# Combining the picked expert rows on VectorE alone, later and in parts, and sending the row maxima from ScalarE's queue

## The edit

- GpSimd's additions and ScalarE's scaling of the picked rows of batches 2 and 3 are gone. VectorE combines all batches: two tiles ahead of step -2, and two in each of the steps -1, 0 and 1, between the maximum of the fourth bound and the joining of the blocks.
- The picked rows of batch 2 lie in the fifth group of slots of `prob`, those of batch 3 in `oT[1]`; the masks are loaded into `oT[0]`. Exponentials and a copy of the attention's output wait for the combinations that read these.
- The layer norm's factors are made in three parts (batch 1; batches 2 and 3 at the end of step 1) and no longer two. Batch 1 has them before its bias of v; GpSimd normalises batches 2 and 3 in steps 1, 2, 5 and 6, two tiles at a time.
- The maxima go in two transfers of 16 rows for each group, issued on ScalarE's queue right after its copy, and no longer in four of 8 rows on SyncE's. `m_neg` is laid out for that.

```diff
-        m_neg = sb("m_neg", [P, 2, 16], F32R, a_ctx)
+        m_neg = sb("m_neg", [P, 2, 2, 2, TB], F32R, a_ctx)
...
-                   for k in range(2)] for g in range(B)]
+                   for k in range(2)] for g in (0, 1, 4)]
+        picked.append([oT[1][:, 2 * k:2 * k + 2, :].rearrange("p a b -> p (a b)").rearrange("p (c d) -> p c d", d=D)
+                       for k in range(2)])
...  SyncE
-            def maxima(g):
-                sp.wait_ge(s["mt_sb"], g + 1)
-                for low in range(2):
-                    for odd in range(2):
-                        row = 64 * odd + 48 + low
-                        sp.dma_start(qst[g // 2 % 3][row:row + 1, 2 * (g % 2):2 * (g % 2) + 2, :].bitcast(F32),
-                                     mT[g % 2][16 * low + 8 * odd:16 * low + 8 * odd + 8, :].bitcast(F32))\
-                            .then_inc(s["m_in"][g % 2], 16)
...
-                if 0 <= step + 1 < NG:
-                    maxima(step + 1)
...  GpSimd
-            def add_picks(g):
-                rows = x[:, TB * g:TB * g + TB, :]
-                for k in range(2):
-                    pool.wait_ge(s["scaled"], 8 * (g - 2) + 4 * k + 4)
-                    if k == 1:
-                        pool.wait_ge(s["added"], 2 * (g - 2) + 1)
-                    nc.gpsimd.tensor_tensor(rows, picked[g][k], rows, ALU.add).then_inc(s["added"], 1)
...
-            for g in (2, 3):
-                add_picks(g)
...
-                if TB <= step + 8 < NT:
+                if -4 <= step < 0:
                     normalise(step + 8)
+                    add_bo(step + 8)
...
-                if TB <= step + 8 < NT:
-                    add_bo(step + 8)
+                if step in (1, 2, 5, 6):
+                    for i in {1: (8, 9), 2: (10, 11), 5: (12, 13), 6: (14, 15)}[step]:
+                        normalise(i)
+                        add_bo(i)
...  ScalarE
-            def scale_picks(g, k):
-                act.wait_ge(FS[0]["pick_in"][g], 32)
-                for c in range(TB):
-                    y, w = picked[g][k][:, c, :], (w1, w2)[k]
-                    nc.scalar.activation(y, y, ACT.Copy, scale=w[:, TB * g + c:TB * g + c + 1]).then_inc(s["scaled"], 1)
...
                 nc.scalar.activation(mT[g % 2][:], banks[0:32, 7, D:D + P], ACT.Copy).then_inc(s["mt_sb"], 1)
+                act.wait_ge(s["mt_sb"], g + 1)
+                for odd in range(2):
+                    row = 64 * odd + 48
+                    act.dma_start(qst[g // 2 % 3][row:row + 2, 2 * (g % 2):2 * (g % 2) + 2, :].bitcast(F32),
+                                  mT[g % 2][16 * odd:16 * odd + 16, :].bitcast(F32)).then_inc(s["m_in"][g % 2], 16)
...
-                if step == -2:
-                    deviations(s, TB, NT, 2)
+                if step == -3:
+                    deviations(s, TB, 2 * TB, 2)
...
+                if step == 1:
+                    deviations(s, 2 * TB, NT, 3)
...  VectorE
-            combine(FS[0], TB, TB + 2, True)
+            combine(FS[0], TB, TB + 2, False)
             keep_lo(0, 0)
-            combine(FS[0], TB + 2, 2 * TB, True)
+            combine(FS[0], TB + 2, 2 * TB, False)
             keep_lo(0, 1)
-            stats_of_pool(2)
+            combined_stats(TB, 2 * TB)
+            norm_factors(s, TB, 2 * TB, 2)
             add_bias_v(0, 0)
             add_bias_v(0, 1)
+            combine(FS[0], 2 * TB, 2 * TB + 2, True)
...
-                if step == -2:
-                    stats_of_pool(3)
-                    norm_factors(s, TB, NT, 2)
...
+                if -1 <= step <= 1:
+                    combine(FS[0], 2 * TB + 4 + 2 * step, 2 * TB + 6 + 2 * step, True)
                 if 0 <= step + 2 < NG:
                     join_blocks(step + 2)
                     maximum(step + 2, 4)
                     put_maxima(step + 2)
+                if step == 1:
+                    norm_factors(s, 2 * TB, NT, 3)
```

More of the change, by code:

```diff
@@ L274, in build @@
             "var", "sd", "rstd", "xn", "bo", "xt_ps", "xt_hi", "xt_lo", "qk_ps", "hi", "lo", "v_ps", "v_sb", "mem",
-            "scaled", "added", "ones_in", "s1", "mx", "joined", "m_hi", "mt_ps", "mt_sb", "s2", "p", "causal", "av", "ot_in",
+            "ones_in", "s1", "mx", "joined", "m_hi", "mt_ps", "mt_sb", "s2", "p", "causal", "av", "ot_in",
             "o_ps", "o_sb", "oc_ps", "oc_hi", "oc_lo", "y", "done")}
@@ L422, in _ @@
                     sp.dma_start(bo[:], bias_o).then_inc(bias_in, 16)
-                    sp.dma_start(oT[1][:, 3, :], masks).then_inc(bias_in, 16)
+                    sp.dma_start(oT[0][:, 3, :], masks).then_inc(bias_in, 16)
                 with sp.Fori(0, LOAD_ROUNDS) as m:
@@ L477, in causal @@
                                             base=0, channel_multiplier=-1).then_inc(s["causal"], 1)
-            def add_picks(g):
-                rows = x[:, TB * g:TB * g + TB, :]
-                for k in range(2):
-                    pool.wait_ge(s["scaled"], 8 * (g - 2) + 4 * k + 4)
-                    if k == 1:
-                        pool.wait_ge(s["added"], 2 * (g - 2) + 1)
-                    nc.gpsimd.tensor_tensor(rows, picked[g][k], rows, ALU.add).then_inc(s["added"], 1)
             def normalise(i):
-                pool.wait_ge(s["rstd"], 2)
+                pool.wait_ge(s["rstd"], min(i // TB + 1, 3))
                 pool.wait_ge(s["xt_ps"], 2 * (i // TB))
@@ L585, in keep_maxima @@
                 if g >= 2:
-                    act.wait_ge(s["m_in"][g % 2], 64 * (g // 2))
+                    act.wait_ge(s["m_in"][g % 2], 32 * (g // 2))
                 nc.scalar.activation(mT[g % 2][:], banks[0:32, 7, D:D + P], ACT.Copy).then_inc(s["mt_sb"], 1)
+                act.wait_ge(s["mt_sb"], g + 1)
[3 more added lines that the diff above has]
+                                  mT[g % 2][16 * odd:16 * odd + 16, :].bitcast(F32)).then_inc(s["m_in"][g % 2], 16)
             def exponentials(step, u):
@@ L597, in exponentials @@
                     act.wait_ge(FS[0]["combined"], 2 * TB)
-                    act.wait_ge(s["added"], 4)
+                elif g == 1 and u == 3:
+                    act.wait_ge(FS[0]["combined"], 3 * TB)
                 nc.scalar.activation(prob_all[:, (ROW_UNITS * g + u) % NPR, :, :], pair_of("score", g, u), ACT.Exp,
@@ L603, in keep_o @@
                 act.wait_ge(s["av"], g + 1)
+                if g == 4:
+                    act.wait_ge(FS[0]["combined"], NT)
                 nc.scalar.activation(oT[g // 4 % 2][:, g % 4, :], banks[:, 7, :], ACT.Copy).then_inc(s["ot_in"], 1)
@@ L622, in attention_scalar @@
                 a_side(step, 0)
-                if step == -4:
-                    scale_picks(3, 0)
-                if step == -2:
-                    deviations(s, TB, NT, 2)
                 if 0 <= step - 1 < NG:
@@ L805, in m_turn @@
                     a_side_left(-2)
-                pe.matmul(banks[0:32, 7, D:D + P], m_neg[:].rearrange("p a b -> p (a b)"), id_r[:],
+                pe.matmul(banks[0:32, 7, D:D + P], m_neg[:].rearrange("p o n a j -> p (o n a j)"), id_r[:],
                           start=True, stop=True).then_inc(s["mt_ps"], 1)
@@ L850, in scores @@
                 if u == 0:
-                    pe.wait_ge(s["m_in"][g % 2], 64 * (g // 2 + 1))
+                    pe.wait_ge(s["m_in"][g % 2], 32 * (g // 2 + 1))
                     if g == 0:
@@ L1112, in _, with attention_vector @@
                     attention_tensor(pe)
-        def attention_vector(dve, link, norm_stats, norm_factors, combine):
+        def attention_vector(dve, link, norm_stats, norm_factors, combine, combined_stats):
             s = AS
             dve.wait_ge(bias_in, 64)
-            nc.vector.tensor_copy(pass_bf[:], oT[1][:, 3, 0:2 * P]).then_inc(cst_bf, 1)
-            nc.vector.tensor_copy(fall_bf[:], oT[1][:, 3, 2 * P:3 * P]).then_inc(cst_bf, 1)
+            nc.vector.tensor_copy(pass_bf[:], oT[0][:, 3, 0:2 * P]).then_inc(cst_bf, 1)
+            nc.vector.tensor_copy(fall_bf[:], oT[0][:, 3, 2 * P:3 * P]).then_inc(cst_bf, 1)
             combine(FS[0], 0, 2, True)
@@ L1181, in put_maxima @@
                 dve.wait_ge(s["joined"], g + 1)
-                m = smax[g % 2][:].rearrange("p o a j -> p (o a) j")[:, :, 3:3 + TB]
-                hi, lo = (m_neg[:, n, :].rearrange("p (r j) -> p r j", j=TB) for n in range(2))
+                m = smax[g % 2][:, :, :, 3:3 + TB]
+                hi, lo = m_neg[:, :, 0, :, :], m_neg[:, :, 1, :, :]
                 nc.vector.tensor_scalar(hi, m, -1.0, None, ALU.mult).then_inc(s["m_hi"], 1)
@@ L1187, in put_maxima @@
                     .then_inc(s["m_hi"], 1)
[L1189 to L1192, removed]
             def divide(i):
@@ L1295, in norm_factors, with combined_stats @@
                     nc.vector.scalar_tensor_tensor(shift[:, a:b], mv[:, a:b, 0], -1.0, rstd[:, a:b], ALU.mult, ALU.mult)
+            def combined_stats(a, b):
+                for i in range(a, b):
```

(8 more changed lines are left out.)

## The program it belongs to

```python
x = x + 0.5 * ffn(layernorm(x))      # 8 experts, 2 picked for each token, and 2 shared ones
x = x + attn(layernorm(x))           # 16 heads of 16
x = x + 0.5 * ffn(layernorm(x))

# end of ffn
picked = all_out[topk_idx, arange(T)[:, None]]
routed_out = (topk_w[..., None] * picked).sum(axis=1)
return shared_out + routed_out

# core of attn
scores = einsum('bsnh,btnh->bnst', k, q) / sqrt(HEAD_SIZE)
scores = triu(scores) + -10000.0 * tril(ones_like(scores), k=-1)
attn = softmax(scores, axis=2)
out = einsum('bnkq,bknh->bqnh', attn, v)
```

## The kernel as it stood

| what | value |
|---|---|
| median of 3 runs | 669.15 us (663.37 to 669.74) |
| profiled execution | 670.17 us, span 668.4 us |
| TensorE busy | 528.2 us (79%) |
| VectorE busy | 411.4 us (62%) |
| ScalarE busy | 268.0 us (40%) |
| GpSimd busy | 243.2 us (36%) |
| mean granted TensorE clock | 0.881 of full speed |

### Profiler output for the unedited kernel

How to read it: one execution, slowest core, us unless ns; L and a number is a source line. 1 busy time by engine, 2 the same in 40 slices (tenths; PEclk the granted TensorE clock), 3 DMA queues, 4 the chain that set the end, 5 groups by cost and what they waited for, 6 DMA issues and landing times.

```text
span 668.4 us, 11318 instructions
## 1 busy us (share of the span) xinstructions
PE 528.2 (79%) x3970; PEld 434.5 (65%) x3970; DVE 411.4 (62%) x822; ACT 268.0 (40%) x432; POOL 243.2 (36%) x322
## 2 busy tenths in 40 slices
PE   0889977999944558889989989765889958999930
PEld 0479867999943436645666655433488957999930
DVE  5667763555538896675686776324567643555537
ACT  1753432333324134654565545612563422333310
POOL 0325760444452444343342322300026750444430
PEclk9989996999985757979999989965699986999985
DMA  6583856666426856256157240000113735444239
GB/s 226 173 244 102 244 183 133 206 206 206 159 102 223 106 72 93 43 60 97 35 66 97 44 55 3 2 1 24 52 39 109 220 133 93 127 127 127 79 119 314
DMA packets 63711, 79.26 MB, mean 119 GB/s; under 512 B 16429, under 2 KB 50157, under 8 KB 63661
## 3 DMA queue, kind: packets, MB, share of 16 engines
q1 hardware_dynamic: 54716, 57.79, 38.1%
q0 software_dynamic: 6816, 18.69, 7.7%
q10 hardware_dynamic: 2128, 2.10, 1.0%
HBM read 34.27 MB, written 31.34 MB: 98 GB/s over the span
## 4 chain that ended last, share of the span: by engine, by line
PE 38%; DVE 15%; POOL 5%; DMA 4%; issue 4%; ACT 3%; SPq 1%; DVEq 0%; POOLq 0%; ACTq 0%
PE banks L331 7%; PE banks L333 6%; PE banks L332 6%; PE banks L880 6%; DVE smax L1168 5%; POOL sorted_x L535 5%; PE banks L861 3%; PE banks L830 2%; DVE x L1313 2%; PE banks L1061 2%; DMA eh<-token_y 1%; DVE x L1307 1%; PE banks L1079 1%; PE banks L891 1%; DVE loT L1142 1%
## 5 line engine op out<-in xcount | busy, mean ns | idle before, releaser
L542 POOL DMA_INDIRECT token_y<-ys,goal x78 | 74.8, 959 | 122.0 <-DVE ys L1494 110.4
L1168 DVE TENSOR_REDUCE smax<-banks 128x2 f32<-128x1024 f32 (+2 forms) x80 | 96.3, 1217 | 33.1 <-PE banks L844 32.7
L599 ACT ACTIVATE prob<-banks 128x1024 f32<-128x1024 f32 x80 | 80.2, 1026 | 32.8 <-PE banks L861 32.7
L535 POOL DMA_INDIRECT sorted_x<-xn,slot x64 | 64.7, 1010 | 26.1 <-issue 18.9
L476 POOL TENSOR_SCALAR_AFFINE_SELECT prob<-prob 128x256 f32<-128x256 f32 x96 | 36.7, 406 | 75.7 <-ACT prob L599 75.2
L331 PE MATMUL banks<-eh,exh 128*128 x156 | 56.0, 359 | 0.0
L332 PE MATMUL banks<-el,exh 128*128 x156 | 52.4, 336 | 0.0
L333 PE MATMUL banks<-eh,exl 128*128 x156 | 52.2, 335 | 0.0
L861 PE MATMUL banks<-qst,kst 50*128 50x512 f32 (+3 forms) x256 | 41.1, 381 | 13.3 <-DVE smax L1168 11.8
L331 PE MATMUL banks<-eh,ehh 128*128 x156 | 44.2, 283 | 4.1 <-DVE ehl L1487 4.1
L713 ACT ACTIVATE ehh<-banks 128x512 fp32r<-128x512 f32 x40 | 23.9, 598 | 57.2 <-PE banks L1079 57.2
(11 more groups left out here) (176 smaller groups left out, 1378.8 us busy)
## 6 DMA issues: line engine op xcount, KB each, us to landing
stage<-sorted_x SPq DMA_DIRECT2D x40, 256.0 KB, 2.9
stage<-w_exp SPq DMA_DIRECT2D x16, 608.0 KB, 4.6
sorted_x<-blank SPq DMA_DIRECT2D x1, 5160.0 KB, 20.7
sorted_x<-blank SPq DMA_DIRECT2D x4, 1290.0 KB, 7.7
qst<-hiT SPq DMA_DIRECT2D x32, 128.0 KB, 4.0
kst<-hiT SPq DMA_DIRECT2D x32, 128.0 KB, 6.0
eh<-token_y SPq DMA_DIRECT2D x8, 512.0 KB, 7.3
x<-x_in SPq DMA_DIRECT2D x4, 512.0 KB, 5.7
```

Of the source, the lines that this page charges most:

```text
L535: pool.indirect_dma_start(out=sorted_x[f], out_offset=bass.IndirectOffsetOnAxis(ap=slot[:, i:i + 1], axis=0), in_=xn[:, i, :], in_offset=N ...
L542: pool.indirect_dma_start(out=token_y, out_offset=bass.IndirectOffsetOnAxis(ap=goal[:, 2 * p + c:2 * p + c + 1], axis=0), in_=ys[p % 2][:, ...
L599: nc.scalar.activation(prob_all[:, (ROW_UNITS * g + u) % NPR, :, :], pair_of("score", g, u), ACT.Exp, scale=HD ** -0.5).then_inc(s["p"], 1)
L1168: nc.vector.tensor_reduce(dst, o, X, ALU.max).then_inc(s["mx"], 1)
```

## Measured

The edit cost 0.99% of the run time.

| what | before | after |
|---|---|---|
| median, 21 runs of each | 667.93 us (659.55 to 674.68) | 672.9 us (668.97 to 680.67) |
| ratio to before | | 1.0099, 95% interval 1.0067 to 1.013 |
| profiled execution | 670.17 us, span 668.4 us | 669.83 us, span 668.1 us |
| mean granted TensorE clock | 0.881 | 0.889 |
| TensorE, VectorE busy | 528.2, 411.4 us | 523.9, 412.6 us |

The account below looks back on a forecast made before the run. From 200 to about 290 us VectorE was taken to set the pace, with TensorE waiting. The terms -6.5 - 2.5 + 7 + 1 - 1.2 were given as about -2.5 us, so 666.5 us, range 660 to 672.

Parts of the forecast that it names:

- The projection of v: At the projection of v: without GpSimd's additions VectorE's pairs return to 0.86 us and TensorE's 6.69 us wait all but vanishes, -6.5 us.
- Statistics and factors out of step -2: Step -2, between two maxima: batch 3's statistics and twelve tiles' factors move away, where TensorE waits 4.51 us; -2.5 us.
- The combinations in three steps: Ahead of each step's last maximum: two tiles' combining, unhidden, 3 x 2.4 = +7 us; collisions with GpSimd's additions about +1 us.
- The factors of batches 2 and 3: In the attention: these factors fall under the next product with v; no time counted for them.
- The strongest way to the other side: Insertions keep TensorE's clock low two more steps, each some 2.5 us longer; early gain smaller, stacking ending no sooner; about 673 us.
- The maxima's transfers: On ScalarE's queue: the only wait on them goes, -1.2 us; ScalarE has time for two issues while TensorE multiplies by v.

## Review

### Why the prediction was wrong

The prediction said 666.5 us, a small gain, with a range of 660 to 672. Measured were 672.9 us against 667.93 us, 1.0% slower. (Its terms add up to -2.2 us, not -2.5; that changes nothing.)

**Main cause.** The combinations of six tiles in three steps stand directly ahead of the maximum for which TensorE's next scores wait. TensorE then stood 2.0 to 2.7 us at this place instead of 0.49 us at most (in the first of the three steps a part of it comes with the moved transfers: with them back on SyncE's queue it was 1.02 us instead of 2.04), and the attention's fourth group of maxima (group 3) came 5.97 us later than before, although the first had come 1.65 us earlier. With the same combinations moved ahead of the steps, into a wait for DMA, that group came 5.8 us earlier, at 74.00 us after the first combination instead of 79.80, and the kernel took 0.989 of the time before (0.976 to 1.001). With them moved just behind the maxima that group came at 73.79 us, as in the kernel before, and the kernel took 0.9999 (0.994 to 1.006), where the changed kernel takes 1.0099. (All three have the moved transfers of the maxima.) These whole times are weaker evidence than the moments read from the traces: the medians of all runs were 669.65 and 674.87 us, against 670.92 us for the kernel before. In the trace with the combinations behind the maxima the later steps lose again what these three gained (last group of maxima at 222.27 us, in the changed kernel 222.63). What should have paid for the combinations did not exist: see the first step.

**The projection of v, forecast at -6.5 us: the step that failed.** TensorE had waited 6.69 us for VectorE, whose paired instructions took 3.42 us beside GpSimd's additions. The prediction expected that without those additions the stage would end 6.5 us earlier. The wait did shrink to 0.56 us, and the pairs fell to 0.88 us. But the next thing that TensorE does (the first bound) needs the stacked q and k, and their twelve transfers filled the DMA engines for 12 us, before as after (share 1.00 and 0.98). TensorE now stood 6.18 us for the last of them. The first bound started 29.1 us after the first combination before and 29.6 us after. With GpSimd's additions cut to one column in the kernel before it started at 29.09 us, behind a wait of 7.48 us for the same transfers. So the wait was real, and removing it was worth nothing: a second one lay under it. The Trainium skill's page "DMA: Bandwidth & Descriptors" (section "Issuing engines are not separate DMA queues") says that DMAs issued by ScalarE, SyncE or GpSimd all run on the same 16 DMA engines; by that, issuing half of the stacking from another queue would save issue time only. No run here tried it.

**Statistics and factors out of step -2, forecast at -2.5 us: about right.** With the first bound 0.5 us later, the first negated maxima came 1.65 us earlier, so the stretch between became 2.2 us shorter. Of the two early gains that were forecast, this one came.

**The combinations in three steps, forecast at 3 x 2.4 us plus 1 us for collisions: about right, a little too high.** From the first to the fourth group of maxima the difference goes from -1.65 to +5.97 us, 7.6 us in all. By two pairs of kernels 1.2 to 1.4 us of these come from the moved transfers (see there), and 6.2 to 6.4 are left. Other executions make it less: the six kernels without combinations ahead of the maxima needed 33.0 to 35.2 us for this stretch, the kernel before the least of all, and the two with them 40.0 and 40.6. The prediction's reason was in part a misreading: the wait of 1.37 us that it named stands one pair of banks earlier and stayed (1.35 us); the one that the combinations lengthen was 0.49 us or none.

**The factors of batches 2 and 3, forecast as hidden: wrong.** VectorE's part was hidden, ScalarE's was not. The square root that the factors need stands in ScalarE's order ahead of an exponential and of the copy of the turned maxima, and it comes when the exponential's table is in use, so ScalarE loads two tables, 1.28 us each. With the combinations out of the way these loads made the step 13.50 us long, and 11.69 us with a copy instead of the root. The Trainium skill's page "ScalarE: Activation LUTs" (section "What ACT_TABLE_LOAD costs") gives about 1,283 ns for a load, and the trace agrees (1.28 us). It adds about 1,380 ns of drain, together 2.66 us for a switch; with the combinations out of the way the root started 1.30 us after its load did, and the load 0.02 us after the exponential before it had ended, so the trace bears out only the load itself. In the kernel before, the root for these batches came before the first exponential and cost no switch.

**The strongest way to the other side, forecast at 673 us.** It had two parts: a low clock for two more steps, and a smaller early gain because the stacking transfers end no sooner. The second was right, and far larger than sized: it took the whole 6.5 us. SyncE issued the first of these transfers 14.3 us after the first combination before and 15.0 us after. The first part held in one step. That 673 us is so near the measured 672.9 is in part luck: it starts from 669.15 us, where the kernel before has a median of 667.93 us, and one pair of profiles shows only 3.3 us of the difference. In the first three of the four slow steps the granted clock was as before (0.50, 0.75 and 0.84 against 0.50, 0.73 and 0.86), so it explains nothing there. In the fourth it was 0.78 against 1.00: behind an idle time of 2.74 us TensorE worked at about 0.5 for some 6 us. The same 97 matmuls kept it busy for 12.73 us instead of 9.76, and these 3.0 us are what the step grew by, 14.58 us against 11.60. Here are both (us, PE, PEld, DVE, ACT and POOL busy, granted clock, DMA share, GB/s), before and after:

```profile
274.43:286.03 11.60, 9.76 (x97) 6.17 (x97) 7.77 (x10) 7.02 (x10) 4.97 (x10) 1.00 0.52 77
```

```profile
277.16:291.74 14.58, 12.73 (x97) 7.46 (x97) 9.38 (x25) 8.27 (x11) 6.54 (x11) 0.78 0.53 75
```

In this step four kernels without the long idle time (before, the one with the moved transfers alone, the one with GpSimd's additions cut, and the one with the root copied) had 1.00. With the maxima back on SyncE's queue and the insertions in place there was again an idle time of 2.75 us, and 0.87. So two causes lie in this step, one over the other: the clock in the changed kernel, and the table loads when the clock is up. That the idle time brought the low clock is read from these six executions; no run varied it alone.

**The maxima's transfers, forecast at -1.2 us: mis-sized, in both directions.** They cost something at the start, where the prediction said that ScalarE had the time: in the first step of the attention the two issues take 1.91 us ahead of a copy that VectorE and then TensorE need. TensorE's wait there was 1.8 us in all five kernels with these transfers on ScalarE's queue and 0.6 us in the three with them on SyncE's. Moved alone, they made that step 9.55 us long instead of 8.35; moved back, the changed kernel's step fell from 11.74 to 10.38 us. (With GpSimd's additions cut and the transfers on SyncE's queue the step took 9.33 us, behind a wait of 0.71 us for the transfers themselves, so the price may be less than these two pairs say.) At the end they gain more than forecast. The wait was 1.2 us, but the interval behind it had a clock of 0.76. Between the maxima of groups 12 and 15 the five kernels with these transfers on ScalarE's queue needed 30.7 us, the three with them on SyncE's queue 34.5 us or more: -3.8 us. Put alone into the kernel before, this part made it 0.9% faster (ratio 0.987 to 0.995).

**The sum, with what was measured:** +0.5 at the projection of v, -2.2 from there to the first maxima (group 0), +7.6 in the three steps with combinations, +3.0 in the fourth step, -1.3 in the fifth, whose clock was better than before (0.93 against 0.83), -0.6 up to group 12 and -3.8 up to group 15: +3.3 us for the attention, in this one pair of profiles.

**What stays open.** The medians differ by 5.0 us and the ratio amounts to 6.6 us; the stage shows 3.3 of them in one pair of executions. The rest isn't located. The start of the attention alone differed by 3.2 us between the two executions, with a granted clock of 0.88 and 0.96 on the way, in code that the change does not touch, so one pair of traces cannot place it. Nor is it shown that the two halves of the change add up: the new combinations without the moved transfers measured 1.0102, with an interval from 0.999 to 1.021.

### What to carry to other kernels

Before a wait is counted as a gain, look for what the engine needs next and ask when that would have come: here twelve transfers filled the DMA engines under the very wait that was removed. Work moved into a pipeline's step costs about its full length if it stands ahead of the instruction that another engine waits for (here some 2 us in each step), and little in a stretch that waits for something else (0.7 to 1.1 us for the same work of all three steps); so look first for an engine's idle time that goes back to a DMA. The same holds for issuing a DMA: two issues, 1.91 us together, ahead of a copy in the chain lengthened TensorE's wait from 0.6 to 1.8 us. A small function of another table on ScalarE's queue, put between exponentials, brings two table loads and whatever its input makes it wait for: 1.8 us of TensorE's time with its input ready, 4.02 us with its input late.

### What the runs showed of the hardware

A short wait can be followed by a stretch of low clock that costs more than the wait. Behind a wait of 1.24 us for a DMA the product with v took 3.81 us instead of 2.36 us, and the interval's granted clock was 0.76 instead of 1.00; the three intervals of this stretch took 34.5 to 36.3 us in all three kernels with four transfers on SyncE's queue (waits of 1.24, 1.60 and 1.72 us, clocks of 0.76, 0.77 and 0.69), and 30.7 us in all five with two on ScalarE's, where the clock stayed at 1.00. The length of the wait alone doesn't decide it: elsewhere in the attention, in the kernel with the moved transfers alone, a group's interval took 15.16 us at 0.81 instead of 12.2 us at 1.00 behind a wait of only 0.82 us. While GpSimd's two-input additions ran, a pair of VectorE's two-input instructions took 3.42 us and not 0.86 us; with the additions cut to one column the pairs took 0.87 us.
